# Four quarters instead of seven operands go through DRAM at the borders of an eight-core chain of seven-product matmuls

### What does this kernel compute?

```python
# attention-like branch, on xn
magnitude = sigmoid(xn @ W_mag.T + b_mag) * 5.0
phi = random_phases * position * 0.01
mem_r = cumsum(magnitude * xn * cos(phi)); mem_i = cumsum(magnitude * xn * sin(phi))
mr, mi = mem_r / sqrt(cumsum(magnitude) + 1e-8), mem_i / sqrt(...)      # along the sequence
phi_q = phi + xn @ W_q.T + b_q
retrieved_r = mr * cos(phi_q) + mi * sin(phi_q)
retrieved_i = mi * cos(phi_q) - mr * sin(phi_q)
context = concat([xn * cos(phi), xn * sin(phi), retrieved_r, retrieved_i])     # 4096 wide
attn = xn + gelu(layernorm(context) @ W1.T + b1) @ W2.T + b2                   # 4096 -> 2048 -> 1024
# feed-forward branch, on xn
h = silu((xn @ w1_w.T) * w1_s) * ((xn @ w2_w.T) * w2_s)                        # 1024 -> 4096
h = gelu((h @ h1_w.T) * h1_s); h = gelu((h @ h2_w.T) * h2_s)                   # 4096 -> 4096, twice
ffn = (h @ w3_w.T) * w3_s                                                      # 4096 -> 1024
y = x + attn + ffn
```

### What does the change do?

- The spill at a border holds only the four quarters B11, B12, B21 and B22. The differences T1 to T4 are formed by VectorE in `ta` at the border, each in one operation over all reloaded blocks (`sum_of`), and in a second one over the last two blocks, which are evicted straight into `ta` (`pair_sums`). `ROLE` says which slot of `ta` has which operand in a stage, so that a sum is written where the stage that ends has left a slot.
- The reloads are issued on ScalarE's queue (`load_b`), in place of SyncE's. Around a projection they are issued inside it, and VectorE makes the sums at its start.
- In the first unit of a stage m5 comes before m6.
- The layer norm's output for w1 is stored as four blocks too, with four buffers in place of two; its statistics are split into three steps at three hooks (`stat0` to `stat2`).
- The weight ring has ten places for nine, the ring for residuals four for seven.
- In the first stage the cast of x moves from VectorE to ScalarE, x is loaded ahead of the constants, GpSimd's first weights wait for the second block of x, and the trigonometric tables are made earlier.

The core of the diff (renamed buffers, semaphores and DVE's removed `forms` are left out):

```diff
-SLOT_ORDER = (0, 1, 3, 6, 5, 2, 4)
-PROD_OF = {0: "m1", 1: "m6", 2: "m4", 3: "m5", 4: "m3", 5: "m2", 6: "m7"}
+ROLE = {}
+for _s in SEVEN:
+    if SRC[_s[0]] == "fw":
+        ROLE[_s] = {"B11": 0, "T2": 1, "T4": 2, "T1": 3, "B22": 4, "B21": 5, "T3": 6}
+    else:
+        _w = ROLE[SEVEN[SEVEN.index(_s) - 1]]
+        ROLE[_s] = {"B11": _w["B11"], "B22": _w["T2"], "T1": _w["T1"], "T3": _w["T3"], "B21": _w["B21"],
+                    "T2": _w["T4"], "T4": _w["B22"]}
+STG_AT = {"B11": 0, "B12": 1, "B21": 2, "B22": 3}
...
-NRING = 7
+NRING = 4
...
-RING = 9
+RING = 10
...
-JOBS[_h[6]] += [("la", 4)]
+for b in range(8):
+    JOBS[_h[6 + b]] += [("trig", b)]
+JOBS[_h[14]] += [("la", 4)]
...
-JOBS[_h[31]] += [("carry", 0)]
-_h = hooks_of(("h2", 0)) + hooks_of(("w3", 0)) + hooks_of(("fw", 1), 2) + hooks_of(("h1", 1))
-_h += hooks_of(("h2", 1)) + hooks_of(("w3", 1)) + hooks_of(("w1", 0)) + hooks_of(("w2", 0))
+JOBS[HOOK[("h2", 0), 0, 0]] += [("carry", 0)]
...
-            _seq[-2] += [("midstat", 2 * t)]
-    _seq += [[], [("midstat", 2 * t + 1)], []]
+            _seq[-2] += [("stat0", 2 * t)]
+            _seq[-1] = [("stat1", 2 * t)] + _seq[-1] + [("stat2", 2 * t)]
+    _seq += [[], [("stat0", 2 * t + 1)], [("stat1", 2 * t + 1)], [("stat2", 2 * t + 1)], []]
...
-    def seven_dram(tensor, half, b, n):
-        return ap(tensor, half * 7 * 128 * 16 * C + b * C, [[16 * C, 128], [128 * 16 * C, 7], [1, n * C]])
+    def four_dram(tensor, half, b):
+        return ap(tensor, half * 4 * 128 * 16 * C + b * C, [[16 * C, 128], [128 * 16 * C, 4], [1, C]])
...
-        def slot_load(s, i):
-            nxt = next_seven(s)
-            sync.wait_ge(p_m[PROD_OF[i]], U0[s] + N_OUT[s[0]])
-            if SRC[nxt[0]] == "ctx":
-                sync.dma_start(out=ta(i, 0, 16), in_=slot_dram(ctxt_d, nxt[1], i, 16)).then_inc(ld_t[i], 16)
-            else:
-                n = N_OUT[s[0]] - 2
-                sync.dma_start(out=ta(i, 0, n), in_=slot_dram(spill_d, spill_half(s), i, n)).then_inc(ld_t[i], 16)
-        def slot_copy(s, i):
-            n = N_OUT[s[0]]
-            sync.dma_start(out=ta(i, n - 2), in_=stg((U0[s] + n - 2) % 2, i)).then_inc(ld_s[i], 16)
         def spill(s, o):
             u = U0[s] + o
-            sync.wait_ge(v_tf, TU[u] + 1)
-            sync.dma_start(out=seven_dram(spill_d, spill_half(s), o, 1),
-                           in_=ap(STG, (u % 2) * 7 * C, [[STGP, 128], [C, 7], [1, C]])).then_inc(st_tf[u % 2], 16)
+            for ev in (ev_c11, ev_c12, ev_c21, ev_c22):
+                sync.wait_ge(ev, TU[u] + 1)
+            sync.dma_start(out=four_dram(spill_d, spill_half(s), o),
+                           in_=ap(STG, (u % 2) * 4 * C, [[STGP, 128], [C, 4], [1, C]])).then_inc(st_tf[u % 2], 16)
...
         def seven_t(s):
-            n = N_OUT[s[0]]
-            for o in range(n - 1):
+            for o in range(N_OUT[s[0]]):
                 hook(s, o, 0)
-                if o:
+                if 1 <= o <= N_OUT[s[0]] - 2:
                     spill(s, o - 1)
                 hook(s, o, 1)
-            sync.wait_ge(st_tf[0], 16 * TF_END[s][0])
-            sync.wait_ge(st_tf[1], 16 * TF_END[s][1])
-            slot_load(s, 0)
-            slot_load(s, 1)
-            slot_load(s, 3)
-            hook(s, n - 1, 0)
-            slot_load(s, 6)
-            slot_load(s, 5)
-            hook(s, n - 1, 1)
-            sync.wait_ge(v_tf, TU[U0[s] + n - 2] + 1)
-            for i in (0, 1, 3, 6, 5):
-                slot_copy(s, i)
-            for i in (2, 4):
-                slot_load(s, i)
-                slot_copy(s, i)
...
+        gpsimd.wait_ge(ld_x[1], 16)
...
-                m6(u)
                 if o:
+                    m6(u)
                     m4(u - 1)
-                m5(u)
+                    m5(u)
+                else:
+                    m5(u)
+                    m6(u)
...
-            scalar.activation(out=sq_all(k), in_=ap(ATT, x_buf(k) * 2048, [[ATTP, 128], [1, 2048]]),
-                              func=AF.Square).then_inc(a_sqx, 1)
+            if k == 4:
+                scalar.wait_ge(a_trig, 8)
+            x = ap(ATT, x_buf(k) * 2048, [[ATTP, 128], [1, 2048]])
+            scalar.activation(out=xb_all(k), in_=x, func=AF.Copy)
+            scalar.activation(out=sq_all(k), in_=x, func=AF.Square).then_inc(a_sqx, 1)
...
+        def load_b(s, quarter):
+            nxt = next_seven(s)
+            slot = ROLE[nxt]["T1" if quarter == "B12" else quarter]
+            left_by = {"B11": "m1", "B22": "m6", "B12": "m5", "B21": "m2"}[quarter]
+            scalar.wait_ge(p_m[left_by], U0[s] + N_OUT[s[0]])
+            if SRC[nxt[0]] == "ctx":
+                scalar.dma_start(out=ta(slot, 0, 16), in_=slot_dram(ctxt_d, nxt[1], STG_AT[quarter], 16)
+                                 ).then_inc(ld_b[quarter], 16)
+            else:
+                n = N_OUT[s[0]] - 2
+                scalar.dma_start(out=ta(slot, 0, n), in_=slot_dram(spill_d, spill_half(s), STG_AT[quarter], n)
+                                 ).then_inc(ld_b[quarter], 16)
...
+                if kind == "proj" and 1 <= i <= 4:
+                    load_b(SEVEN[SEVEN.index(next_seven(s)) - 1], ("B11", "B22", "B12", "B21")[i - 1])
...
+            roles = ROLE[next_seven(s)]
+            def dest(o, quarter):
+                if o >= n - 2:
+                    return ta(roles["T1" if quarter == "B12" else quarter], o)
+                return stg((U0[s] + o) % 2, STG_AT[quarter])
 
             def c11(o):
...
             done = q_total(scalar, s)
             if done:
                 scalar.wait_ge(v_ph, done)
-            for o in range(n):
-                u = U0[s] + o
-                copy_m1(u)
+            for o in range(n - 1):
+                copy_m1(U0[s] + o)
                 if o:
                     c22(o - 1)
                     c21(o - 1)
                 hook(s, o, 0)
                 if o:
                     c12(o - 1)
-                c11(o)
+                if o < n - 2:
+                    c11(o)
                 hook(s, o, 1)
-            c21(n - 1)
-            c22(n - 1)
-            c12(n - 1)
+            o, u = n - 1, U0[s] + n - 1
+            soon = not late(s)
+            copy_m1(u)
+            c11(o - 1)
+            if soon:
+                scalar.wait_ge(st_tf[0], 16 * TF_END[s][0])
+                scalar.wait_ge(st_tf[1], 16 * TF_END[s][1])
+                load_b(s, "B11")
+                load_b(s, "B22")
+            scalar.wait_ge(p_m["m6"], u + 1)
+            c22(o - 1)
+            hook(s, o, 0)
+            if soon:
+                load_b(s, "B12")
+            scalar.wait_ge(p_m["m5"], u + 1)
+            c22(o)
+            c12(o - 1)
+            c11(o)
+            hook(s, o, 1)
+            if soon:
+                load_b(s, "B21")
+            c21(o - 1)
+            c21(o)
+            c12(o)
 
         def seven_r(s):
             q_total(scalar, s)
-            for o in range(N_OUT[s[0]]):
+            n = N_OUT[s[0]]
+            reload = next_seven(s) is not None and SRC[next_seven(s)[0]] == "ctx"
+            for o in range(n):
                 copy_m1(U0[s] + o)
+                if o == n - 1 and reload:
+                    for par in range(4):
+                        scalar.wait_ge(st_n[par], 16 * 4 * (next_seven(s)[1] + 1))
+                    load_b(s, "B11")
+                    load_b(s, "B22")
                 hook(s, o, 0)
+                if o == n - 1 and reload:
+                    load_b(s, "B12")
                 hook(s, o, 1)
+                if o == n - 1 and reload:
+                    load_b(s, "B21")
...
+        def form(s, what, first, n):
+            at = ROLE[next_seven(s)]
+            b11, b21, b22, t1, t2, t3, t4 = [ta(at[q], first, n) for q in ("B11", "B21", "B22", "T1", "T2", "T3", "T4")]
+            out, x, y = {"T3": (t3, b22, t1), "T1": (t1, t1, b11), "T2": (t2, b22, t1), "T4": (t4, b21, t2)}[what]
+            formed[what] += 1
+            vector.tensor_tensor(out=out, in0=x, in1=y, op=ALU.subtract).then_inc(v_t[what], 1)
+        formed = {"T1": 0, "T2": 0, "T3": 0, "T4": 0}
+        def sum_of(s, what):
+            end, loads = U0[s] + N_OUT[s[0]], 16 * LT_N[next_seven(s)]
+            if what == "T3":
+                vector.wait_ge(ld_b["B22"], loads)
+                vector.wait_ge(ld_b["B12"], loads)
+                vector.wait_ge(p_m["m7"], end)
+            elif what == "T1":
+                vector.wait_ge(ld_b["B11"], loads)
+                vector.wait_ge(v_t["T3"], formed["T3"])
+            elif what == "T2":
+                vector.wait_ge(v_t["T1"], formed["T1"])
+                vector.wait_ge(p_m["m4"], end)
+            else:
+                vector.wait_ge(ld_b["B21"], loads)
+                vector.wait_ge(v_t["T2"], formed["T2"])
+                vector.wait_ge(p_m["m3"], end)
+            form(s, what, 0, 16 if SRC[next_seven(s)[0]] == "ctx" else N_OUT[s[0]] - 2)
+        def sums(s):
```

(101 more changed lines are left out.)

203 lines of the change are left out of this document (77 added, 126 removed).

### What did one profiled run look like?

One profiled execution on the slowest core, in us unless ns is written; L12 is line 12 of the kernel. 1 busy time (PEld: TensorE's weight loads), 2 busy tenths in 40 slices (PEclk: granted clock), 3 DMA queues, 4 the chain that ended last, 5 costly groups with the idle time before them and its releaser, 6 DMA issues.

```text
span 3303.0 us, 41163 instructions; the slowest of 8 cores (3281.1 to 3303.0 us)
## 1 busy us (share of the span) xinstructions
PE 2949.3 (89%) x13236; PEld 1334.7 (40%) x13504; DVE 1847.9 (56%) x2947; ACT 889.3 (27%) x1209; POOL 267.0 (8%) x496
## 2 busy tenths in 40 slices
PE   7998999996899995899999899799999676995998
PEld 3443444442344442344444344344444322442443
DVE  7562466771567762475466577567775444443345
ACT  2443321112243332223233333333342112210110
POOL 0001000010000000010000000000000000000000
PEclk9998999997999997999999999899999887998999
DMA  8775788888777778795599877977777998979768
GB/s 183 169 165 140 149 186 184 170 175 241 164 157 161 155 148 261 175 208 100 110 183 217 180 157 158 226 176 156 156 161 175 267 258 242 187 181 265 162 130 223
DMA packets 287746, 599.49 MB, mean 182 GB/s; under 512 B 18992, under 2 KB 172464, under 8 KB 280112
## 3 DMA queue, kind: packets, MB, share of 16 engines
q0 software_dynamic: 70848, 249.59, 45.9%
q1 hardware_dynamic: 216688, 347.25, 33.6%
HBM read 668.34 MB, written 162.00 MB: 251 GB/s over the span
## 4 chain that ended last, share of the span: by engine, by line
PE 65%; DMA 18%; DVE 6%; issue 5%; SPq 3%; ACT 2%; another core or an unknown queue 0%; DVEq 0%; ACTq 0%; POOL 0%; POOLq 0%
PE ps L1018 49%; PE ps L956 11%; DMA ctxt_d<-att 6%; PE ps L980 3%; DMA ta<-stg 3%; DMA wr<-h_t 3%; SPq L712 2%; DMA q_d<-sc 2%; DMA ta<-ctxt_d 1%; DMA wr<-w_t 1%; ACT att L1195 1%; DVE wr L1637 1%; DMA res_d<-att 1%; DVE att L1419 1%; SPq L707 0%
## 5 line engine op out<-in xcount | busy, mean ns | idle before, releaser
L1018 PE MATMUL ps<-ta,wr 128*128 128x512 bf16 x10097 | 2269.4, 384 | 230.6 <-DMA ta<-ctxt_d 74.1
L1018 PEld LDWEIGHTS ps<-ta,wr 128*128 128x128 bf16 x10304 | 1015.5, 99 | 1478.7 <-issue 302.6
L956 PE MATMUL ps<-wr 128*128 128x512 bf16 x2005 | 442.5, 380 | 5.5 <-DVE stg L1675 2.1
L956 PEld LDWEIGHTS ps<-wr 128*128 128x128 bf16 x2048 | 200.7, 98 | 244.7 <-issue 6.3
L856 POOL DMA_DIRECT2D wr<-h_t x256 | 137.4, 537 | 1506.9 <-PE ps L1018 977.1
L1256 ACT ACTIVATE stg<-ps,cst 128x512 bf16<-128x512 f32 x180 | 123.2, 687 | 496.1 <-DVE ps L1692 203.0
L980 PE MATMUL ps<-wr 128*128 128x512 bf16 x753 | 179.1, 400 | 81.4 <-DMA wr<-wmag_t 41.0
L1637 DVE TENSOR_TENSOR wr<-wr 128x2048 bf16<-128x2048 bf16 (+1 forms) x96 | 112.9, 1176 | 191.1 <-PE ps L980 73.5
L1659 DVE TENSOR_TENSOR sc<-ps,sc 128x512 f32<-128x512 f32 x96 | 66.1, 689 | 238.3 <-PE ps L1018 126.3
L1602 DVE SCALAR_TENSOR_TENSOR ta<-ps,cst,sc 128x512 bf16<-128x512 f32 x128 | 93.4, 748 | 161.2 <-PE ps L956 97.7
L1700 DVE TENSOR_TENSOR ps<-ps,sc 128x512 f32<-128x512 f32 x96 | 67.0, 698 | 188.6 <-PE ps L1018 188.2
(11 more groups left out here) (156 smaller groups left out, 1933.9 us busy)
## 6 DMA issues: line engine op xcount, KB each, us to landing
wr<-h_t POOLq DMA_DIRECT2D x256, 512.0 KB, 7.6
spill_d<-stg SPq DMA_DIRECT2D x68, 896.0 KB, 5.5
ta<-spill_d SPq DMA_DIRECT2D x28, 1792.0 KB, 22.4
wr<-w_t POOLq DMA_DIRECT2D x96, 512.0 KB, 9.0
wr<-fw_t POOLq DMA_DIRECT2D x64, 512.0 KB, 6.4
ctxt_d<-att SPq DMA_DIRECT2D x32, 896.0 KB, 14.0
ta<-ctxt_d SPq DMA_DIRECT2D x14, 2048.0 KB, 32.5
ctx_d<-att SPq DMA_DIRECT2D x32, 512.0 KB, 6.4
```

Source lines behind the costliest of these rows:

```text
L956: ins = tensor.matmul(psum[2 * q + which][:, 0:C], ring_w(item, 8 * which + k), xn_mov(s, k, half), start=(k == 0), stop=(k == 7))
L1018: ins = tensor.matmul(psum[bank][:, 0:C], ring_w(item, k), ta(i, k), start=(start and k == 0), stop=(k == nk - 1), skip_group_check=not start)
```

### How fast was the old version?

| what | value |
|---|---|
| time, median of three | 3328.65 us |
| the profiled execution: its time | 3305.22 us |
| the profiled execution: span of the slowest core | 3303.0 us |
| spans of the eight cores | 3281.1 to 3303.0 us |
| mean granted clock of TensorE, by core | 0.951 to 0.954 |
| TensorE (PE) busy | 2949.3 us, 89% |
| VectorE (DVE) busy | 1847.9 us, 56% |
| ScalarE (ACT) busy | 889.3 us, 27% |
| moved by the DMA engines | 599.49 MB, mean 182 GB/s |

### What did the forecast say?

TensorE was taken to bound mid-stage, with DMA engines nearly fully busy at the borders, where it runs dry. 124 - 30 + 12 + 8 + 6 = 120 us less gave 3209 us, range 3155 to 3268.

### What happened to the run time?

The kernel now needs 4.1% less time.

The changed kernel takes 3189.92 us (median; lowest 3184.96) against 3325.74 us: a ratio of 0.9585, 95% interval 0.9559 to 0.9611. In some executions, of either kernel, the cores of one die or of both run at a lower granted clock and take some per cent longer; those are left out of every comparison here.

What follows compares the result with a forecast made beforehand.

Steps and rivals of the forecast that it cites:

- The reload term: At six big borders: 5.5 to 6.3 MB less reloaded at 280 GB/s, 20 to 22 us each, 124 us less.
- The sums: Four VectorE sums per border, 4.3 to 4.9 us each; 5 us exposed per border, 30 us added in all.
- The term for the stretches between the borders: Less store traffic and the tenth weight place return about 8 of 19 us TensorE idles in the second h1 stage.
- The queue term: At the borders, a queue of their own for reloads returns 12 of the 39.4 us TensorE waits for ScalarE evictions.
- The other side: Evictions and weight sums stand behind reload waits; every border stalls 35 us instead of 30, about 3360 us; slower 0.05.
- Start and clock: Start changes a few us either way; shorter gaps at borders raise the granted clock, perhaps 6 us less.

### Why the time was forecast rightly, and which terms of it were not

3209 us were forecast, with a range of 3155 to 3268; 3189.92 were measured. Direction, range and place of the largest gain, the borders between the stages, were right. That the sum came so near was in part luck: two of its terms were far off, in opposite directions, a third was not there at all, and 120 us less were forecast where 136 were measured.

**The main cause.** The kernel moves four quarters instead of seven operands, and that pays twice, at the borders and between them. Averaged over the cores, the eight borders fall from 722.6 to 658.4 us and the stretches between them from 2170.2 to 2126.0, together 108 of the 119 us by which the mean span falls. At the borders it is the reloaded bytes: with three of the seven slots reloaded only one block long, and nothing else changed, the old kernel's borders fell to 669.8 us and its time to a ratio of 0.9748; with three more slots reloaded in the changed kernel its borders rose to 799.9 us, above the old ones, and its time to 3327.5 us. Between the borders it is the stores and the forms (the seven operands that VectorE made of each block): the old kernel storing four blocks of seven lost 27 us there, and 17 more without three of its four subtractions per block. These are differences of single executions, and the old kernel's scatter by up to 20 us between the borders. No run took back the new order of two products in a stage's first unit, the statistics in three steps or the changes to the first stage.

**The reload term was too large.** The forecast took 5.5 to 6.3 MB less at 280 GB/s whole at each of six borders, 124 us, less 30 for the sums. With three slots reloaded short in the old kernel, which needs no sums, the borders lost 53 us and the time, by its ratio, 84 us (69 to 100): less than half of the term by the one measure, two thirds of it by the other. The step that failed is that the bytes' time was taken to come off the gap whole. When three slots were cut, TensorE's wait for the small copies of one block went only from 53.5 to 45.4 us, that for the projection's weights from 41.0 to 32.3, that for its evictions from 39.4 to 22.8, and that for the reloads of the w1 stages, four of seven in full, from 74.1 to 59.5: other transfers and steps ended next. Nor does the rate hold: at the six borders the DMA engines moved 214 to 282 GB/s before and 180 to 211 after. In the changed kernel three slots more cost 141 us at the borders, since there each sum waited for its own slot as well; so the price of the same bytes depends on what waits for them.

**The sums.** The forecast had four sums at each border at 4.3 to 4.9 us each, of which 5 us would be exposed. Their length was right: two of 8192 elements take 8.9 us. By the Trainium skill's page "VectorE: DVE Perf Modes", in the section on the perf-mode tier table, such an operation on bf16 in SBUF runs in the 2x mode and takes 1224 ns for 2048 elements; the trace agrees (1226 ns). No run took the sums out, so their price was not measured; but against the old kernel with short reloads and moved copies, which has no sums, the changed kernel's border into the first w1 stage is 5 us longer (89.7 after 84.7) and that into the second 17 us (89.2 after 72.2), and the four into the h2 and w3 stages are 1 to 12 us shorter. So 5 us was low at the two borders where a w3 or w2 stage ends. VectorE's timeline of the changed kernel at the border into the second w1 stage (start, us, and what ended the idle time):

```profile
2894.17 0.75 DVE L1742 SCALAR_TENSOR_TENSOR stg<-ps,cst,stg 128x512 f32<-128x512 f32 x1 [12.31 <-DMA stg<-part_d]
...
2914.90 0.75 DVE L1742 SCALAR_TENSOR_TENSOR stg<-sc,cst,stg 128x512 f32<-128x512 f32 x1 [18.59 <-DMA stg<-part_d]
...
2926.60 0.75 DVE L1742 SCALAR_TENSOR_TENSOR stg<-ps,cst,stg 128x512 f32<-128x512 f32 x1 [10.34 <-DMA stg<-part_d]
...
2932.91 8.94 DVE L1638 TENSOR_TENSOR ta<-ta 128x8192 bf16<-128x8192 bf16 x2
```

TensorE goes on at 2941.99, after 36.78 us, when the second of these sums is done. The sums stand in VectorE's program order behind outputs that wait for 256 KB residual loads, and the chain of work shows one such load behind a 42.49 us store of y:

```profile
2880.81 42.49 DMA y_fm<-stg
2923.36 8.78 DMA stg<-part_d
```

The load goes into the place of the ring that this store empties, and the ring has four. The last of the four reloads was issued at 2886.8 and none took over 36.3 us, so all had landed by 2923.1, some 10 us before the first sum. With seven places, and nine for the weights, this border was 80.0 us long instead of 89.2 (78.0 before the change), and the whole time was the same, as the first sig stage took 6.7 us more. The ring is not all of it: with seven places a residual load there took 46.17 us by itself, and TensorE's longest wait for a sum was 41.5 us.

**The term for the stretches between the borders was far too small.** Smaller stores and a tenth place in the weight ring were put at 8 us, from the idle time of one stage. It was 44 net, and 61 before the loss in the second fw stage: with the context branch's small steps placed as before, the changed kernel spends 2109.1 us there. The stage was 16 us longer (246.1 after 230.1) when 24 of its 32 places between products carried steps instead of 16; undoing only this brought it back to 233.5 and gave 3164.3 to 3166.3 us, the shortest time measured here. Of the 61 us, stores and forms account for about 44; the other 17 were not taken apart, and the scatter of the old kernel is as large.

**The queue term was wrong.** The forecast had 12 us for a queue of the reloads' own, out of the wait for the projection's evictions. With the reloads back on SyncE's queue the changed kernel took 3188.98 us, and that wait, 39.4 us before the change, was 25.6 us there and 24.9 us with the new queue. By the Trainium skill's page "DMA: Bandwidth & Descriptors", in the section on issuing engines, DMAs started by different engines run on the same 16 DMA engines and interleave, so a second issuing engine saves only time at the sequencer. By that rule the queue gives next to nothing, and the runs agree: in the old kernel, moving the small copies to another queue gave a ratio of 0.9986.

**The other side.** The forecast gave a chance of 0.05 to a slower kernel, in which ScalarE and VectorE wait for reloads in program order and every border stalls longer. Two of the six large borders did become longer, those into the w1 stages, by 1 and 10 us on the slowest core. There it was the sums that stood behind VectorE's outputs, which waited for residual loads, and not the outputs behind reloads.

**Start and clock.** A few us either way were forecast for the start; ahead of the first h1 stage it is 9 us less, 357.1 to 348.2, in the means. A higher granted clock was put at 6 us. It rose, from 0.951 to 0.954 up to 0.964 to 0.970; what of the 119 us that is was not separated.

### What carries over to other kernels?

When a reload is made smaller, look for the transfer or step that ends second and size the gain by that, not by bytes over rate. Look just as hard at the steady part: smaller stores and three small operations less per stored block gave about 44 us here between the borders, against 53 at the borders from reloading 5.5 to 6.3 MB less at a time. After adding work to a stage with spare time on its other engines, look at that stage again: packing small steps at three of four places between products, in place of two, cost 13 to 16 us, about what a whole border gained. Where one execution is compared with one, look first at how far an unchanged part differs between executions; here it was 20 us.

### What had not been expected

- In the old kernel, seven copies of 128 KB between two SBUF tensors, issued on a queue other than that of the shortened reloads, still held TensorE for 20.7 us at one border.
- The two rings came out even: with four places for residual blocks and ten for weights, in place of seven and nine, one border was 9 us longer, the first sig stage 7 us shorter and four other borders 2 to 4 us shorter, and the times are 3189.92 us and 3191.0 to 3195.3 us.
- A 256 KB store of y took 42.5 us to land beside 8.4 MB of reloads that had been issued on another queue. At the same border of the kernel before, where one queue issued both, seven such stores took 45.0 us in the median.
